# A selective scan and an expert layer on one core: the gate and the up weights loaded apart

## The edit

Each w_gu load becomes two, one of the gate columns and one of the up columns (runs of 512 numbers), each with a semaphore of its own. The gate half of tile g is issued once the gate product of tile g-2 is complete, the up half once its up product is. TensorE waits for the gate half before the gate product and for the up half before the up product.

```diff
-        w_gu_in = [sem(f"w_gu_in{i}") for i in range(2)]
+        w_gu_in = [[sem(f"w_gu_in{i}_{half}") for half in range(2)] for i in range(2)]
...
-        gate_up_at = {piece_step[g - 2, ROWS_T - 1] + 1 if g >= 2 else FIRST_SLOT - 10 + 4 * g: g for g in range(TILES)}
+        gate_up_at = {}
+        for g in range(TILES):
+            for half in range(2):
+                asked = piece_step[g - 2, KB * (half + 1) - 1] + 1 if g >= 2 else FIRST_SLOT - 10 + 4 * g
+                gate_up_at.setdefault(asked, []).append((g, half))
...
-            def load_gate_up(g):
+            def load_gate_up(g, half):
+
                 wait(sp, "tables", batch_of(g))
                 if g == 1:
                     full(sp, "base", PE_BASED, TB - 1)
                 if g >= 2:
-                    full(sp, "up", g - 2)
+                    full(sp, "up" if half else "gate", g - 2)
                 e = sp.value_load(t_exp[0:1, g:g + 1], min_val=0, max_val=E - 1)
-                sp.dma_start(w_gu[:, g % 2], expert_weights[bass.ds(e, 1), :, :, 0:2 * H].rearrange("a p k w -> (a p) k w"))\
-                  .then_inc(w_gu_in[g % 2], 16)
+                units = slice(half * H, (half + 1) * H)
+                sp.dma_start(w_gu[:, g % 2, :, units], expert_weights[bass.ds(e, 1), :, :, units].rearrange("a p k w -> (a p) k w"))\
+                  .then_inc(w_gu_in[g % 2][half], 16)
...
-                if st in gate_up_at:
-                    load_gate_up(gate_up_at[st])
+                for g, half in gate_up_at.get(st, ()):
+                    load_gate_up(g, half)
...
+                if j == 0:
+                    pe.wait_ge(w_gu_in[g % 2][half], (g // 2 + 1) * 16)
                 if j == 0 and half == 0:
-                    pe.wait_ge(w_gu_in[g % 2], (g // 2 + 1) * 16)
```

More of the change, by code:

```diff
@@ L338, in selective_scan_moe_kernel @@
                 down_at.setdefault(asked, []).append((g, half))
-        assert len(gate_up_at) == len(rows_at) == TILES
+        assert len(rows_at) == TILES
         def rows_sent(c):
```

## The computation

```python
x = x + selective_scan(layernorm(x), ...)          # 16 states per channel, sequential in time
xn = layernorm(x)
choices = top_2(router(xn))                        # 2 of 8 experts per token
sorted_xs = xn[tokens sorted by expert]            # 8192 rows
gate_out = ragged_dot(sorted_xs, w_gate, ...)      # per expert 512 x 1024: gate and up side by side
activation = gelu(gate_out[:, 0, :]) * gate_out[:, 1, :]
expert_outputs = ragged_dot(activation, linear, ...)   # per expert 512 x 512
out = x + weighted sum of each token's two expert outputs
```

## The kernel as it stood

| what | value |
|---|---|
| median of 3 runs | 1447.0 us |
| profiled execution | 1447.75 us, span 1446.0 us |
| busy: TensorE, VectorE, ScalarE, GpSimd | 1302.8, 1162.6, 933.5, 993.8 us |
| granted TensorE clock, mean | 0.967 of full speed |
| moved over the span | 333.05 MB, mean 230 GB/s |
| loads of w_gu | 71 of 2048 KB |

### Its profile

How to read it: one execution, slowest core, us unless ns; L and a number is a source line. 1 busy time by engine, 2 the same in 40 slices (tenths; PEclk the granted TensorE clock), 3 DMA queues, 4 the chain that set the end, 5 groups by cost and what they waited for, 6 DMA issues and landing times.

```text
span 1446.0 us, 25849 instructions
## 1 busy us (share of the span) xinstructions
PE 1302.8 (90%) x8198; PEld 977.6 (68%) x8198; DVE 1162.6 (80%) x1841; ACT 933.5 (65%) x1589; POOL 993.8 (69%) x888
## 2 busy tenths in 40 slices
PE   5688689667999999999999999999979889999996
PEld 2345344435777778777777777678867667888875
DVE  2998898899999998999999999999998444545450
ACT  4778878755796679667967796779556333333332
POOL 4987979877987998799879987998681521111111
PEclk9799899888999999999999999999999989999999
DMA  3112130235796988698869787878896799999995
GB/s 113 45 37 66 45 111 31 84 117 207 231 290 204 313 246 285 214 316 244 282 223 316 243 277 232 301 227 271 294 301 204 265 356 341 355 343 348 343 356 136
DMA packets 153480, 333.05 MB, mean 230 GB/s; under 512 B 32448, under 2 KB 32960, under 8 KB 153344
## 3 DMA queue, kind: packets, MB, share of 16 engines
q1 hardware_dynamic: 137280, 293.31, 58.5%
q0 software_dynamic: 16064, 38.09, 11.4%
HBM read 284.36 MB, written 47.00 MB: 229 GB/s over the span
## 4 chain that ended last, share of the span: by engine, by line
PE 45%; DVE 14%; issue 12%; POOL 12%; ACT 10%; DMA 5%; SPq 2%; DVEq 0%; POOLq 0%; ACTq 0%
PE bank L1286 21%; PE bank L1299 10%; POOL dbu L615 9%; PE bank L1219 6%; DVE h L969 5%; DVE x L985 4%; DMA w_down<-expert_weights 3%; ACT bank L811 2%; PE bank L1248 2%; PE bank L1186 2%; PE bank L1179 1%; PE bank L1208 1%; ACT L860 1%; DMA delta<-expert_weights 1%; ACT rows L835 1%
## 5 line engine op out<-in xcount | busy, mean ns | idle before, releaser
L615 POOL TENSOR_TENSOR dbu<-du,brep 128x512 f32<-128x512 f32 x512 | 671.8, 1500 | 68.3 <-DVE h L969 51.0
L969 DVE TENSOR_TENSOR_SCAN h<-bank,state,dbu 128x512 f32<-128x512 f32 x512 | 648.1, 1275 | 44.1 <-ACT bank L811 43.7
L1286 PEld LDWEIGHTS bank<-xT,w_gu 128*128 128x128 f32 x4544 | 538.6, 193 | 70.1 <-issue 60.2
L1286 PE MATMUL bank<-xT,w_gu 128*128 128x128 f32 x4544 | 558.2, 277 | 15.5 <-ACT u L842 9.0
L811 ACT ACTIVATE bank<-delta,a_neg 128x512 f32<-128x512 f32 x512 | 350.0, 687 | 253.8 <-DVE h L969 252.4
L1219 PEld LDWEIGHTS bank<-ident,h 128*128 128x128 f32 x2048 | 246.5, 146 | 213.1 <-issue 79.1
L1219 PE MATMUL bank<-ident,h 128*128 128x128 f32 x2048 | 324.5, 284 | 72.9 <-DVE x L985 48.0
L985 DVE SCALAR_TENSOR_TENSOR x<-bank,ct,x 128x512 f32<-128x512 f32 x440 | 321.3, 730 | 19.6 <-PE bank L1219 18.1
L644 POOL DMA_INDIRECT out<-ysb,aux x71 | 112.3, 1582 | 251.4 <-ACT ysb L872 201.9
L1299 PE MATMUL bank<-w_down,act 128*128 128x512 f32 x432 | 208.4, 599 | 8.7 <-DMA w_down<-expert_weights 6.5
L1004 DVE STREAM_TRANSPOSE xT<-xt 32x128 f32<-32x128 f32 x416 | 125.8, 302 | 48.3 <-DMA xt<-sorted_rows 43.0
(11 more groups left out here) (149 smaller groups left out, 1033.2 us busy)
## 6 DMA issues: line engine op xcount, KB each, us to landing
w_gu<-expert_weights SPq DMA_DIRECT2D x71, 2048.0 KB, 9.6
w_down<-expert_weights SPq DMA_DIRECT2D x108, 512.0 KB, 8.9
brep<-b_rows SPq DMA_DIRECT2D x127, 256.0 KB, 6.3
xt<-sorted_rows SPq DMA_DIRECT2D x71, 256.0 KB, 6.4
delta<-expert_weights SPq DMA_DIRECT2D x34, 512.0 KB, 9.0
x_in<-x SPq DMA_DIRECT2D x8, 1024.0 KB, 6.3
out<-x SPq DMA_DIRECT2D x8, 1024.0 KB, 12.5
aux<-sorted_rows SPq DMA_DIRECT2D x142, 0.5 KB, 5.8
```

The costliest lines, as they stand in the source:

```text
L615: gp.tensor_tensor(dbu[:, st % BR], du[:, c % 2, k], brep[:, m % BRR], ALU.mult).then_inc(S["dbu_ready"], 1)
L969: V.tensor_tensor_scan(h[:, m % HG, k], da[st % DAR][:], dbu[:, st % BR], state[:, n, k:k + 1], ALU.mult, ALU.add).then_inc(S["scan_done"], 1)
L1286: last = nc.tensor.matmul(ring_bank(what, g)[:, j * P:(j + 1) * P], w_gu[:, g % 2, k, half * H + j * P:half * H + (j + 1) * P], xT[:, g % ...
```

## A guess before measuring

After the scan TensorE was taken to set the pace, at 10.58 us a tile, with the DMA engines also busy. Taking 3 to 9 us off the hole, less some 2 us for packets, gave 1442 us, range 1436 to 1458.

## Timing with the edit

The edit cost 1.1% of the run time.

The changed kernel takes 1464.07 us (median of 4 runs, 1459.12 to 1465.95) against 1446.44 us before (4 runs). The ratio is 1.0114, with a 95% interval of 1.0084 to 1.0144: 1.1% slower, and above the predicted range.

What follows compares the result with a forecast made beforehand.

Steps and rivals of the forecast that it cites:

- TensorE waits for no gate or up weights in the scan: In the scan, and likewise in the steady tail, the change was to win nothing.
- The hole of 6.50 us: First tile after the scan: TensorE's idle, read as waiting for gate and up weights, should close by 2.9 to 6.5 us.
- The prediction's way to a slower kernel: Tail: added packets at half of 111 ns cost 24 tiles about 1.3 us each; about 1470 us; slower by over 0.3%: 0.25.
- the 0.5 us of headroom: Steady tail: DMA engines could rise from 347 to 364 GB/s, 5% of a tile's 10.58 us.
- The predicted gain of about 5 us: Whole kernel: net saving forecast from the hole after the scan, less the packets' cost.
- the sum: Whole kernel: 3 to 9 us off the hole after the scan, less some 2 us for packets, about 5 us.

## Afterwards

### Why the prediction was wrong

The main cause: in one step of the scan, in each of four chunks, the gate half is now asked for ahead of two down loads in SyncE's program, and those come too late for TensorE. VectorE, which needs what TensorE does next, falls behind, and the scan ends 17.3 us later. With the order of these requests turned round in that step alone, the kernel took 1447.16 us instead of 1464.07, against 1448.26 for the kernel before.

- The prediction said that TensorE waits for no gate or up weights in the scan, so that nothing is won there. This is the step that failed: it put the scan at nothing, and the scan lost 17.3 us. It looked at who waits for the load that changes, and not at what stands behind that load in the line of the engine that issues it. SyncE issues its loads in program order and stands at each one's wait. Asked for earlier, the gate half waits for a gate product that ends only after the down loads could have gone: at the first such step these were issued at 473.99 us instead of 466.68, behind 1 MB more of weights. The Trainium skill says (DMA: Bandwidth & Descriptors, Anatomy of one DMA, a section on loads that GpSimd issues) that the DMA engines do not wait on semaphores and that any such wait is made by the issuing sequencer before dispatch. The trace agrees for SyncE's loads: the 7.3 us stand before SyncE's issue of the down loads and not in their flight, which over the whole execution got shorter (a median of 6.4 us to landing after, 8.9 before).
- How it costs 17 us. TensorE waits 2.71, 3.44, 2.12 and 5.44 us for the down weights in four chunks, 13.7 us together. After three of these waits the next four matmuls take 3.54, 3.75 and 3.48 us instead of 1.98, 4.8 us more: in those stretches the granted clock reads 0.56, 0.53 and 0.66 of full speed, so near its lower level, 1.2 GHz, for much of them, and it had been full before the idle (1.00 from 470 to 477.5 us). That is 18.5 us of TensorE's time. VectorE waits for the transposes behind it, 3.52, 4.88, 1.35 and 6.19 us at these four places, and its waits for transposes from 340 to 1150 us grow from 12.0 to 29.9 us, 17.9 us more. They are 12.7 us with the order turned round. The 6.5 us that the kernel before waits for down weights at other steps can't be set against the loss: with five gate halves put back beside their up halves they are gone as well, and the scan ends only 2.2 us sooner than before.
- The wait by itself is not enough. With SyncE's wait alone and the loads whole, the down loads went out 5.8 us late at the first such step and landed in time, and the kernel took 1449.74 us (ratio 1.0011, 0.9992 to 1.0029). In the changed kernel they went out another 1.5 us later, behind 1 MB, and with the chunk's 1 MB store put ahead of them too it took 1473.25 us. So what is issued ahead of the down loads counts as well as the wait; no run has those bytes ahead without the wait.
- GpSimd's wait for the late store looked like the cause, as it grew from 7.6 to 22.4 us. It is not: with the down loads put back ahead of the gate half 15.0 us of it stood, and the kernel took 1447.16 us; with the store put ahead of the gate half none was left, and it took 1473.25.
- The hole of 6.50 us in TensorE's work before an early tail tile was to close by 2.9 to 6.5 us. This was right at that place: 6.50 us became 2.01. It was given back two tiles later, where TensorE waited 4.29 us for rows that took 12.08 us to land, and the slow stretch of 10.25 us came there instead. The tail took 304.2 us against 304.5. I read it so: with DMA engines at a share of 1.03 to 1.05, half a load that lands sooner moves the hole to what lands next. No run tests this, and the traces show one more thing: SyncE asked for those rows 35.8 us after the first down product of the tail, and before the change for the same tile's rows 32.2 us after it.
- The prediction's way to a slower kernel, an added packet at half of 111 ns, gave about 1470 us. The time came near that, but by luck and not for that reason. The packets' time of the loads' queue is 59.5% of 16 times 1463.0 us after and 58.5% of 16 times 1446.0 us before: 393 us more for 37,488 packets, by that estimate 10.5 ns each and not 55. (The kernel with the wait alone, with no packet added, shows 83 us more too, so the figure is good to a few ns.) With only five gate halves put back, all packets stayed and the kernel took 1444.28 us. A tile's 512 added packets then cost 512 times 10.5 ns over 16 engines, 0.3 us, inside the 0.5 us of headroom that the prediction had read, and TensorE did not wait in the steady tail.
- The predicted gain of about 5 us is near what is left without the fault of order: with five gate halves put back the kernel took 1444.28 us against 1448.26, 0.26% less. But it does not come from the hole as the sum had it. In the profiled executions the scan ends 2.2 us sooner and the tail takes 303.1 us instead of 304.5, with TensorE's hole of 6.50 us again turned into one of 1.63 us and one of 4.20 us later.

### What to carry to other kernels

When a load is asked for earlier, read what its issuing engine does next: its wait, and its bytes, now stand ahead of every later request of that engine. Look in the schedule for the steps where the new wait ends last and a load behind it has little slack (here four of 512 steps made the whole loss), and order the requests of a step by when they are needed. An engine's longer wait after a change is not yet the cause of the loss; put that wait back or take it away alone before believing it.

### What the runs showed that I had not expected

- Runs of 2 KB in place of 4 KB cost little: 10.5 ns for each added packet in the changed kernel, as the estimate above has it. With five gate halves put back the packets' time is 60.0% of 16 times 1442.4 us, 313 us more than before, or 8.3 ns a packet.
- Short idle times of TensorE cost more than themselves: after waits of 2.71, 3.44 and 5.44 us four matmuls took 3.5 to 3.8 us instead of 1.98, and after one of 2.12 us they took 1.95. The stretches (granted clock, DMA share and GB/s are the last three columns):

```profile
480.70:484.40 3.70, 3.63 (x7) 1.66 (x8) 0.55 (x1) 0.93 (x3) 3.34 (x4) 0.56 1.06 317
...
627.00:633.00 6.00, 4.55 (x9) 2.41 (x10) 1.22 (x2) 1.59 (x4) 4.22 (x4) 0.53 1.06 348
774.00:778.00 4.00, 2.41 (x9) 1.19 (x9) 2.65 (x4) 2.64 (x6) 3.79 (x4) 1.00 1.06 317
924.00:929.00 5.00, 4.40 (x10) 2.17 (x11) 0.44 (x1) 0.00 (x0) 1.55 (x2) 0.66 1.05 393
```

- SyncE's issue of a load is not always short: in the changed kernel, at the start of the tail, two issues of down loads took 4.13 and 3.12 us near 1175 and 1180 us, against a median of 0.38 us. The kernel before has issues of up to 3.44 us there. What makes them long no run tests.
